# One ring of seven PSUM banks for scores, maxima and projections, with one exp per bank

**Trace summary.** The page is one execution under the profiler, slowest core; times in us unless marked ns, Lnnn a source line. Parts: engine busy times, 40 slices in busy tenths (PEclk is TensorE's granted clock), DMA queues, the critical chain, the costliest instruction groups (busy, mean ns, idle before and its releaser), DMA issues. The chain is left out here.

```text
span 351.4 us, 9106 instructions
## 1 busy us (share of the span) xinstructions
PE 333.8 (95%) x2947; PEld 197.1 (56%) x2947; DVE 294.0 (84%) x1251; ACT 214.7 (61%) x277; POOL 178.4 (51%) x325
## 2 busy tenths in 40 slices
PE   7799999999999999999999999999999998999990
PEld 3444464556556555645564565456455544798980
DVE  7979778898899889889898998899898974867765
ACT  3402567777767768677777777776677784333320
POOL 8400334734654474357445534843434469787633
PEclk9999989999999999999999999999999999999997
DMA  5797242554265327624541653185100010002021
GB/s 155 288 296 250 62 123 64 197 171 123 62 245 174 109 73 261 168 73 169 198 121 34 245 147 110 41 288 165 49 2 5 5 34 1 3 30 62 30 62 60
DMA packets 33903, 41.75 MB, mean 119 GB/s; under 512 B 3136, under 2 KB 17472, under 8 KB 33856
## 3 DMA queue, kind: packets, MB, share of 16 engines
q1 hardware_dynamic: 33696, 40.91, 36.7%
q10 hardware_dynamic: 160, 0.26, 0.2%
HBM read 21.76 MB, written 18.87 MB: 116 GB/s over the span
## 5 line engine op out<-in xcount | busy, mean ns | idle before, releaser
L903 DVE CUSTOM_DVE_ANT_0 masked<-psum,mask 128x384 bf16<-128x384 f32 (+3 forms) x512 | 218.9, 487 | 30.7 <-PE psum L490 26.5
L803 ACT ACTIVATE pt<-psum 128x1024 f32<-128x1024 f32 x160 | 158.4, 1021 | 51.8 <-PE psum L473 51.2
L1082 POOL TENSOR_SCALAR_AFFINE_SELECT pt<-pt 128x512 f32<-128x512 f32 x128 | 79.6, 634 | 95.7 <-ACT pt L803 93.9
L490 PE MATMUL psum<-kx,qx 33*128 33x384 f32 (+3 forms) x512 | 91.8, 354 | 1.6 <-DVE nm L903 0.7
L513 PE MATMUL psum<-pt,vx 128*32 128x256 f32 (+2 forms) x1280 | 92.1, 388 | 1.1 <-ACT oT L817 0.8
L473 PE MATMUL psum<-qx,kx 35*128 35x384 f32 (+3 forms) x512 | 75.4, 342 | 0.5 <-ACT pt L803 0.5
L490 PEld LDWEIGHTS psum<-kx,qx 33*128 33x128 f32 x512 | 53.2, 186 | 37.8 <-DVE nm L903 18.6
L473 PEld LDWEIGHTS psum<-qx,kx 35*128 35x128 f32 x512 | 45.7, 185 | 29.0 <-issue 15.1
L513 PEld LDWEIGHTS psum<-pt,vx 128*32 128x32 f32 x1280 | 30.3, 109 | 38.3 <-issue 23.6
L903 DVE DVE_READ_ACCUMULATOR2_ANT nm<- 128x1 f32 x512 | 42.6, 83 | 0.0
L1070 POOL TENSOR_SCALAR nm_parts<-nm 128x16 fp32r<-128x16 f32 x32 | 6.6, 206 | 51.3 <-DVE nm L903 50.3
(11 more groups left out here) (64 smaller groups left out, 273.6 us busy)
## 6 DMA issues: line engine op xcount, KB each, us to landing
scr_q<-parts SPq DMA_DIRECT2D x16, 512.0 KB, 3.6
scr_k<-parts SPq DMA_DIRECT2D x16, 512.0 KB, 5.0
qx<-scr_q SPq DMA_DIRECT2D x64, 128.0 KB, 2.6
kx<-scr_k SPq DMA_DIRECT2D x62, 128.0 KB, 2.7
xa<-L_attn_x SPq DMA_DIRECT2D x8, 256.0 KB, 3.2
res<-L_attn_x SPq DMA_DIRECT2D x8, 256.0 KB, 2.8
out<-yo SPq DMA_DIRECT2D x8, 256.0 KB, 2.3
qx<-nm_T SPq DMA_DIRECT2D x64, 8.0 KB
```

The lines of the kernel that those rows point to most:

```text
L490: last = pe.matmul(bank[:, col:col + width], qx[u][at:at + KM, 2 * g + hh // 2, P * i:P * i + P].bitcast(F32R), kx[u][at:at + KM, 2 * g + ...
L803: act.activation(pt[G % 2][:, 2 * s:2 * s + 2, :], pair_of("S", G, s), ACT.Exp, scale=SM_SCALE).then_inc(exp_done, 1)
L903: dve.tensor_tensor_reduce(masked[count % 4][:, 0:width], bank[:, col:col + width], mask[:, T - width:T], -1.0, 3.0e38, ALU.add, ALU.min, ...
L1082: pool.affine_select(out=blocks, in_=blocks, pattern=[[0, HG], [1, P]], compare_op=ALU.is_ge, fill=0.0, base=0, channel_multiplier=-1).the ...
```

**Starting point.**

| | us |
|---|---|
| median of 3 runs (lowest, highest) | 353.31 (351.82, 355.0) |
| the profiled execution | 353.12 |
| its span in the trace | 351.4 |
| PE busy | 333.8 (95%) |
| DVE busy | 294.0 (84%) |
| ACT busy | 214.7 (61%) |
| POOL busy | 178.4 (51%) |

**Reference program.**

```python
x = L0_attn_x                                   # (8, 512, 128) fp32: 8 sequences of 512 tokens
q, k, v = split(x @ w_qkv)                      # 16 heads of width 8
att = softmax(causal(q @ k.T / sqrt(8)))        # (8, 16, 512, 512)
x = layernorm(x + att @ v)
h = silu(x @ wg.T) * (x @ wu.T)                 # int32 weights / 127, hidden 384
x = layernorm(x + h @ wd.T)
```

**Change tried.** All turns of PSUM except the values share one ring of seven banks (0 to 6), in the order of `BANK_TURNS`. A turn waits for the consumer of the turn seven before it, whichever engine that is. A bank of scores is filled, waited for and exponentiated by itself: ten exps of 512 a group in place of five of 1024. The orders of TensorE, ACT, VectorE and POOL are rewritten. Before the first group, the maxima of group 1 and two banks of group 2 are filled ahead of the first scores.

```diff
-        st_ps = [psum[:, 0:2, :], psum[:, 2:4, :]]
-        mx_ps = [psum[:, 4, :], psum[:, 5, :], psum[:, 6, :]]
+GROUP_TURNS = (
+    "m0 s0 s1 m1 m2 s2 s3 m3 m4 s4 s5 n o s6 m5 m6 s7 s8 s9 m7 m8 v x m9",
+    "m0 s0 m1 s1 s2 m2 s3 s4 s5 n s6 m3 s7 s8 m4 m5 q m6 m7 m8 s9 k m9",
+    "m0 s0 s1 m1 m2 n m3 s2 s3 s4 o s5 m4 m5 s6 m6 s7 s8 m7 m8 m9 s9",
+    "s0 m0 s1 m1 s2 m2 s3 n m3 s4 s5 m4 s6 m5 s7 m6 s8 s9 m7 m8 m9",
+)
+RING = 7
+        def bank_of(*turn):
+            return psum[:, BANK_TURNS.index(turn) % RING, :]
+        def bank_free(*turn):
+            t = BANK_TURNS.index(turn) - RING
...
+            if kind == "S":
+                return [(exp_done, UNITS * at[0] + at[1] + 1)]
...
             def project_q(b):
                 if b < B:
-                    project(b, 0, take_pair("Q", b)[:, 0, :])
+                    project(b, 0)
+                else:
+                    add_zeros(4)
...
             def later_values(V, *pieces):
                 if V > 0:
                     values(V, *pieces)
+                else:
+                    add_zeros(2 * len(pieces))
...
             def group1(G):
                 V, M, b = G - 1, G + LAG, G // NG
-                values(V, "0a")
-                scores(G, 0)
...
+                maxima(M, 0)
+                scores(G, 0)
+                maxima(M, 1)
+                scores(G, 1, 2)
+                values(V, "0a", "0b")
+                maxima(M, 2)
+                scores(G, 3, 4, 5)
+                values(V, "3", "2")
+                turn_negmax(G + 1)
+                scores(G, 6)
+                maxima(M, 3)
+                scores(G, 7, 8)
+                maxima(M, 4, 5)
+                project_q(b + 2)
+                maxima(M, 6, 7, 8)
+                scores(G, 9)
+                project_k(b + 2)
+                values(V, "1")
+                maxima(M, 9)
...
+            def exps(G, *banks):
+                for n in banks:
+                    act.wait_ge(st_full, UNITS * G + n + 1)
                     if G > 1:
-                        act.wait_ge(pv_piece, PIECES * (G - 2) + pieces_read(G - 2, s))
-                    act.activation(pt[G % 2][:, 2 * s:2 * s + 2, :], pair_of("S", G, s), ACT.Exp,
-                                   scale=SM_SCALE).then_inc(exp_done, 1)
+                        act.wait_ge(pv_piece, PIECES * (G - 2) + pieces_read(G - 2, n))
+                    act.activation(pt[G % 2][:, n, :], bank_of("S", G, n), ACT.Exp, scale=SM_SCALE).then_inc(exp_done, 1)
...
+                elif n == 1:
+                    exps(G, 0, 1, 2, 3, 4, 5)
+                    copy_negmax(G + 1)
+                    exps(G, 6, 7, 8)
+                    copy_q_or_k(b + 2, 0)
+                    copy_q_or_k(b + 2, 1)
+                    exps(G, 9)
                     copy_out((G - 2) // 2)
```

More of the change, by code:

```diff
@@ L79, with pieces_read @@
 PIECES = 5
-PIECE_ORDER = (("0a", "1", "0b", "2", "3"), ("0a", "1", "0b", "2", "3"), ("0a", "0b", "2", "3", "1"), ("0a", "0b", "1", "2", "3"))
-def pieces_read(V, s):
+PIECE_ORDER = (("0a", "3", "2", "0b", "1"), ("0a", "0b", "3", "2", "1"), ("0a", "0b", "2", "1", "3"), ("0a", "0b", "2", "3", "1"))
+def pieces_read(V, n):
+    if V == 0:
+        return PIECES
     order = PIECE_ORDER[V % NG]
-    return 1 + max(order.index(piece) for piece in (("0a", "0b"), ("0a", "0b"), ("1", "3"), ("1", "3"), ("2",))[s])
@@ L89, in score_turns @@
[L89 to L103, removed]
@@ L106, in maxima_turns, with bank_turns @@
[L106 to L115, removed]
+    return 1 + max(order.index(piece) for piece in (("0a", "0b") if n < HG else ("1", "3") if n < 2 * HG else ("2",)))
+GROUP_TURNS = (
[4 rows of a table added]
+)
+def bank_turns():
+    turns = [("X", 0), ("Q", 0), ("K", 0), ("V", 0), ("X", 1), ("Q", 1), ("K", 1), ("W", 0), ("W", 1), ("W", 2)]
+    turns += [("M", 0, k) for k in range(MX)]
+    turns += [("M", 1, 0), ("M", 1, 1), ("M", 1, 2), ("M", 1, 3), ("N", 0)] + [("M", 1, k) for k in range(4, 8)]
+    turns += [("M", 1, 8), ("M", 1, 9), ("M", 2, 0), ("M", 2, 1)] + [("S", 0, n) for n in range(4)]
+    turns += [("M", 2, 2), ("M", 2, 3), ("N", 1), ("S", 0, 4), ("S", 0, 5), ("M", 2, 4), ("S", 0, 6), ("S", 0, 7)]
+    turns += [("M", 2, 5), ("M", 2, 6), ("S", 0, 8), ("S", 0, 9), ("M", 2, 7), ("M", 2, 8), ("M", 2, 9)]
+    for G in range(1, GROUPS - 1):
+        b = (G - 1) // NG
+        for turn in GROUP_TURNS[(G - 1) % NG].split():
+            if turn[0] == "s":
+                turns.append(("S", G, int(turn[1])))
+            elif turn[0] == "m" and G + LAG < GROUPS:
+                turns.append(("M", G + LAG, int(turn[1])))
+            elif turn == "n":
@@ L116, in maxima_turns @@
                 turns.append(("N", G + 1))
-            if k == (3, None, 5, None)[n] and G > 1:
+            elif turn == "o" and G > 1:
                 turns.append(("O", (G - 3) // 2))
-    return turns + [("O", 2 * B - 1)]
-SCORE_TURNS = score_turns()
-MAXIMA_TURNS = maxima_turns()
+            elif turn in ("q", "k") and b + 2 < B:
+                turns.append((turn.upper(), b + 2))
+            elif turn == "v" and b + 1 < B:
+                turns.append(("V", b + 1))
+            elif turn == "x" and b + 2 < B:
+                turns.append(("X", b + 2))
@@ L126, in attention_ffn @@
+    G = GROUPS - 1
+    return turns + [("S", G, n) for n in range(8)] + [("X1",), ("S", G, 8), ("S", G, 9), ("O", 2 * B - 2)]
+BANK_TURNS = bank_turns()
+RING = 7
 def attention_ffn(nc, x, w_qkv, w_gate, w_up, w_down, out):
@@ L303, in bank_free @@
             return [(mx_reduced, HG * NB * at[0] + blocks_to(at[1] + 1))]
[L305 to L311, removed]
+        x1_ps = bank_of("X1")
+        last_out = bank_of("S", GROUPS - 1, 9)
         def y_ps(c):
-            return psum[:, 4, :] if c < B - 1 else x1_ps
-        last_pair = SCORE_TURNS.index(("S", GROUPS - 1, SLOTS - 2)) % 2
-        ff_pairs = [(psum[:, 2 * p, :], psum[:, 2 * p + 1, :]) for p in (last_pair, 1 - last_pair)] + [(psum[:, 5, :], pv_ps)]
+            return bank_of("O", 2 * B - 2) if c < B - 1 else x1_ps
+        ff_pairs = [(bank_of("S", GROUPS - 1, 5), bank_of("S", GROUPS - 1, 6)),
+                    (bank_of("S", GROUPS - 1, 7), bank_of("S", GROUPS - 1, 8)), (last_out, pv_ps)]
         def ff_ps(c, m):
@@ L407, in _ @@
         def _(pe):
[L408 to L411, removed]
             def take_bank(*turn):
@@ L464, in scores @@
                 u, g = G // NG % 2, G % NG
-                if G < GROUPS:
-                    if s == 0:
+                for n in banks:
+                    if n == 0:
                         pe.wait_ge(nm_loaded[G % 2], NM_LOADED * (G // 2 + 1))
[L468 to L476, removed]
+                    bank = take_bank("S", G, n)
+                    blocks = [(hh, j) for hh in range(HG) for j in range(NB) if key_block_place(hh, j)[0] == n]
+                    for hh, j in blocks:
+                        col, width, at = key_block_place(hh, j)[1], T - P * j, 64 * (hh % 2)
+                        last = pe.matmul(bank[:, col:col + width],
+                                         kx[u][at:at + KS, 2 * g + hh // 2, P * j:P * j + P].bitcast(F32R),
+                                         qx[u][at:at + KS, 2 * g + hh // 2, P * j:T].bitcast(F32R),
+                                         start=((hh, j) == blocks[0]), stop=((hh, j) == blocks[-1]), skip_group_check=True)
@@ L477, in scores, with maxima @@
                     last.then_inc(st_full, 1)
-            def maxima(M, k):
+            def maxima(M, *banks):
                 if M < GROUPS:
                     u, g = M // NG % 2, M % NG
-                    if k == 0:
-                        pe.wait_ge(qk_loaded[u][g], LOADED * (M // NG // 2 + 1))
-                    for k in (k, k + 1):
+                    for k in banks:
+                        if k == 0:
+                            pe.wait_ge(qk_loaded[u][g], LOADED * (M // NG // 2 + 1))
@@ L611, in group3 @@
                 values(V, "0a", "0b")
+                maxima(M, 1)
+                scores(G, 2)
+                maxima(M, 2)
+                scores(G, 3)
                 turn_negmax(G + 1)
-                maxima(M, 2)
-                scores(G, 2)
-                scores(G, 3)
+                maxima(M, 3)
+                scores(G, 4, 5)
                 maxima(M, 4)
+                values(V, "2")
+                scores(G, 6)
+                maxima(M, 5)
+                scores(G, 7)
+                maxima(M, 6)
+                values(V, "3")
+                scores(G, 8, 9)
+                maxima(M, 7, 8)
                 values(V, "1")
-                scores(G, 4)
-                maxima(M, 6)
-                values(V, "2", "3")
-                maxima(M, 8)
+                maxima(M, 9)
             pe.wait_ge(zeros_set, 1)
@@ L625, in _ @@
             pe.wait_ge(ident_made, 1)
-            turn_x(0, take_pair("X0")[:, 0, :])
+            turn_x(0)
             keep_busy(2)
```

(10 more changed lines are left out.)

280 lines of the change are left out of this document (134 added, 146 removed).

**Outcome.** Change in run time: -4.3%.

The changed kernel takes 337.35 us (median of 4, 336.43 to 341.24) against 353.21; the ratio is 0.957, with an interval of 0.948 to 0.966. Executions more than 1.5% above the fastest of the same kernel had a lower mean clock and are left out of all medians and ratios. Forecast were 343 us, 335 to 352. The spans of the two profiled executions, 334.7 and 351.4 us, differ by 16.7.

A forecast was written before the change was run, and what follows sets the result against it. PE was taken as the bound, DVE 2.4 us behind, both held up by small rings. An element falls from 32.5 to 30.8 us: 353.1 - 11.5 + 1.5 = 343.1 us, range 335 to 352.

The forecast's parts named there:

- Who is the bound: Steady element before the change: PE's steps sum to 31.1 of 32.5 us, so PE bounds it, DVE 2.4 us behind.
- Switches: PE going over to all rows and back: 0.2 us each, 17 for 20 an element, 0.6 us saved.
- Pairs keep: PE's banks of maxima and scores: splitting slots into single banks costs nothing; bound 0.33 us for each pair falling apart.
- The pairs' price: PE's pairs of banks of maxima or scores: 0.33 us each, 40 an element, 13.2 us.
- the old waits: PE's stalls in an element before the change: 1.4 us, taken to fall to 0.3 us with the shared ring.
- The sum: Whole kernel: 6.75 elements save 11.5 us, start and end lose 0.5 and 1.0, giving 343.1 us.
- The walk: New order through one element: DVE starves four times, 0.45 to 1.1 us each, at no cost; 0.1 us slack at N.
- Exps: ACT's 40 exps for 20 an element: 1.2 to 3.6 us more, busy 25 to 27.5 us, hidden by PE.
- Start: Before the steady groups: group 1 begins between 42 and 43.5 us; +0.5 us, between -1.5 and +2.
- End: Last groups: seven zero matmuls on PE's path, last maxima to first score 8.5 us for 7.6; +1.0 us, at most 1.5.
- Late maxima: Negated maxima reach PE late at N behind POOL's split; gain gone at 0.36 us each, 367 us at 0.9; chance 0.11.
- The clock: Steady part: the clock falls in each element, v and x at half clock, 353 us or more; chance 0.03.

**Why the prediction held, point by point.**

- *Who is the bound.* "PE is the bound, with DVE 2.4 us behind it" was half right. PE's time is felt in both places where it was added (0.46 and 0.56 of 0.54 us), but DVE's is felt too, in full in group2.
- *Switches.* Three fewer, and the run with four more cost 0.2 us each as forecast. That agreement is partly luck: PE's own price is 0.30, of which a vanished wait gave 0.1 back. At 0.30 the three fewer saved 0.9 us an element and not 0.6.
- *Pairs keep.* The split into single banks lost no pairs, as counted.
- *The pairs' price was the mis-sized term.* I charged 40 pairs at 0.33 and 17 edges at 0.1, 14.9 us. The 17 stretches of banks in the element after take 13.3 us in all, waits at N left out (0.91 and 0.96 us for three pairs and an edge, where I had 1.09): 1.6 us less. The price came from a pair that stands alone, though 163.99 to 164.23 of the earlier trace rows, quoted beside it, has 0.24 for a pair within a run.
- *So the old waits were larger than I said.* From start to start, the 20 stretches of banks in the element before (147.54 to 180.05) take 16.1 us. At what such stretches take without a wait in either trace (0.43 us for one pair, about 0.70 for two, 0.93 for three, 0.24 for each more) they would take 13.7: 2.4 us of waits and not 1.4. By the same prices the element after has 0.7 us of waits, 0.6 of them ahead of N. So waits fell by 1.7 us an element and fewer switches saved 0.9, 2.6 in all; I had 1.1 and 0.6. The mechanism was the forecast one, and its size was too small.
- *The sum.* The spans differ by 16.7 us and I forecast 10. Of the 6.7 between them, 5.4 lie in the 27 steady groups (16.9 saved, 11.5 forecast), 1.0 at the start and 0.3 at the end.
- *The walk.* DVE starving in group0, group1 and not at all in group2 and group3 is what the trace shows: waits of 0.30 at m9 of group0, 1.03 at m3 and 0.40 at m9 of group1, none over 0.1 behind them. I had one more, at the start of group2, and slacks of 0.1 us that turned into waits of 0.2 and 0.3 at N.
- *Exps.* 0.49 us apart and 0.60 alone, ACT busy for 25.0 us of an element (25 to 27.5 predicted), hidden. From copy to copy of v ACT is busy for 24.9 us and was for 24.0: 0.9 more, where the rows gave 1.2 to 3.6.
- *Start.* Group 1 begins at 43.1 (42 to 43.5 predicted), and M = 4 at 51.3 against 51.8: the dip of the clock from 48 us isn't in this trace. Nor is it in that of the kernel before with short exps, where M = 4 begins at 50.5. Taking the dip out, the new start is 0.8 us longer than the old one (0.5 predicted), but the forecast counted from a kernel with the dip, and by that the start came out 0.5 us shorter. That the dip comes and goes with the execution fits the 351.8 to 355.0 us of the kernel before, but wasn't traced.
- *End.* Group 31's first score came 1.5 us later as counted from the last maxima (1.0 predicted), but that cost next to nothing: from the last maxima to the first down projection it is 25.5 us and was 25.4. Before, PE had waited 1.16 us for DVE there, and the later arrival used this up. The step failed in that I followed PE alone.
- *Rivals.* Late maxima (0.11) showed up as 0.6 us of waits an element, and the run with N later shows that they cost nothing. The clock (0.03) stayed at 1.00 in the steady part of the traced execution after, and fell in every kernel whose ring was shallower, split or released late.

What stays open: what the ring of seven would give to the old orders, which no run tried, so that the gain isn't divided between ring, orders and short exps; whether the waits bring the clock down; and how far a clock dip explains the spread from 336.4 to 341.2 of the kernel after, which I saw only in the mean clock (0.996 to 0.980) of its executions.

**What to carry to other kernels.**

Count banks as stock: for each long stretch in which an engine makes nothing for a consumer, the turns that can be in flight times the consumer's time for one must cover it, and one shared ring in the order of use covers uneven stretches that two fixed rings of the same total don't. These orders, written for a depth of seven, were worse than the old ones at six; change order, depth and size of the release together, and take the price of a step from a run like the one it will stand in, not from a lone one. Ask of both engines at every meeting point: of PE's 1.5 us more at the end nearly nothing was felt. In every kernel here that was short of banks the clock fell as well, so read the granted clock beside every stretch before explaining a difference.

**What was unexpected of the hardware.**

One bank fewer cost 31 us, of which some 2.8 us an element (19 us) are waits at full clock; every other element took 2.6 us more, with a mean granted clock of 0.90 and 0.50 in the middle of it. TensorE stayed at 1.2 GHz for 60 us on end (120 to 180 us, split rings) while it read as busy throughout. "TensorE: Matmul & The Clock Gate", section "A second HAM failure mode: psum-queue depth-cycling", in the Trainium skill tells of a kernel that cycles through PSUM banks, whose short idle gaps between groups of matmuls let the clock go back and forth between its two levels. The ring of six agrees, with elements at 1.00 and 0.90 in turn; the 60 us at the lower level are not in that account. And without the seven useless zero matmuls at the end, 1.5 us of PE, the kernel is at best 0.9 us faster, and in the one execution traced the clock was down to 0.50 from 268 to 278 us.
